# A decoder layer on eight cores: the tail's second normalisation made from the tokens ahead of the memory plus shares times a product of memory and weights

**Profiler page.** The page is one execution under the profiler, slowest core; times in us unless marked ns, Lnnn a source line. Parts: engine busy times, 40 slices in busy tenths (PEclk is TensorE's granted clock), DMA queues, the critical chain, the costliest instruction groups (busy, mean ns, idle before and its releaser), DMA issues.

```text
span 223.9 us, 4345 instructions; the slowest of 8 cores (222.5 to 223.9 us)
## 1 busy us (share of the span) xinstructions
PE 215.5 (96%) x1114; PEld 181.2 (81%) x1114; DVE 142.9 (64%) x324; ACT 121.6 (54%) x275; POOL 137.7 (61%) x146
## 2 busy tenths in 40 slices
PE   7599999999999999999999999999999999998995
PEld 6389888888888888888888888888888888676884
DVE  2475776575757665757884747474747477468473
ACT  2345776464646565656475656575656555155110
POOL 2426576767686979696978686868697924010500
PEclk9999999999999999999999999999999999999999
DMA  5944405784918060605050506050501010000002
GB/s 130 285 147 142 143 1 97 206 202 165 258 46 247 36 190 0 187 0 192 1 189 3 188 1 188 1 192 1 187 13 37 1 49 0 0 0 3 1 4 94
DMA packets 7609, 21.42 MB, mean 96 GB/s; under 512 B 1632, under 2 KB 2016, under 8 KB 7456
## 3 DMA queue, kind: packets, MB, share of 16 engines
q1 hardware_dynamic: 7296, 21.13, 31.6%
q10 hardware_dynamic: 288, 0.00, 0.1%
HBM read 20.61 MB, written 0.52 MB: 94 GB/s over the span
## 4 chain that ended last, share of the span: by engine, by line
PE 89%; DMA 3%; DVE 2%; ACT 2%; issue 1%; SPq 0%; POOL 0%; DVEq 0%; ACTq 0%; POOLq 0%
PE score_ps L458 19%; PE q_ps L429 6%; PE q_ps L430 6%; PE k_ps L430 6%; PE k_ps L429 6%; PE q_ps L431 6%; PE k_ps L431 6%; PE out_ps L429 3%; PE out_ps L430 3%; PE out_ps L431 3%; PE vc_ps L431 3%; PE vc_ps L430 3%; PE vc_ps L429 3%; DMA w_raw<-in_w_first 3%; PE k_ps L452 1%
## 5 line engine op out<-in xcount | busy, mean ns | idle before, releaser
L353 POOL TENSOR_TENSOR w_sp<-w_raw,w_sp 128x512 fp32r<-128x512 f32 x47 | 62.9, 1342 | 9.3 <-ACT w_sp L709 6.1
L886 DVE TENSOR_REDUCE negm<-score_ps 128x1 f32<-128x512 f32 x63 | 43.1, 690 | 33.8 <-PE score_ps L458 33.7
L743 ACT ACTIVATE E<-score_ps,negm 128x512 f32<-128x512 f32 x63 | 43.3, 691 | 25.6 <-DVE negm L886 25.4
L458 PE MATMUL score_ps<-qk 128*128 128x512 f32 x189 | 48.4, 391 | 0.0
L458 PEld LDWEIGHTS score_ps<-qk 128*128 128x128 f32 x189 | 34.4, 188 | 6.7 <-issue 0.2
L709 ACT ACTIVATE w_sp<-w_raw 128x512 fp32r<-128x512 f32 x48 | 30.0, 625 | 5.9 <-DMA w_raw<-in_w_first 5.9
L905 DVE SCALAR_TENSOR_TENSOR acc<-E,rz,acc 128x256 f32<-128x256 f32 x45 | 26.2, 582 | 8.2 <-DVE rz L893 8.2
L350 POOL TENSOR_TENSOR acc_sp<-acc,ones 128x256 fp32r<-128x256 f32 x15 | 9.2, 614 | 28.4 <-DVE acc L905 28.4
L429 PE MATMUL q_ps<-xT,w_sp 128*128 128x512 f32 x60 | 23.5, 392 | 0.0
L430 PE MATMUL q_ps<-xT,w_sp 128*128 128x512 f32 x60 | 23.5, 392 | 0.0
L431 PE MATMUL q_ps<-xT,w_sp 128*128 128x512 f32 x60 | 23.3, 389 | 0.0
(11 more groups left out here) (212 smaller groups left out, 422.4 us busy)
## 6 DMA issues: line engine op xcount, KB each, us to landing
w_raw<-in_wqkv SPq DMA_DIRECT2D x15, 768.0 KB, 5.8
wo_raw<-in_wo SPq DMA_DIRECT2D x16, 256.0 KB, 3.5
x_rows<-in_x SPq DMA_DIRECT2D x4, 256.0 KB, 5.1
W_raw<-in_WT SPq DMA_DIRECT2D x1, 1024.0 KB, 8.1
w_raw<-in_w_first SPq DMA_DIRECT2D x3, 256.0 KB, 7.6
xaw_raw<-in_xaw SPq DMA_DIRECT2D x1, 640.0 KB, 6.6
BT_raw<-in_BT SPq DMA_DIRECT2D x1, 512.0 KB, 5.8
bias_b<-in_bias SPq DMA_DIRECT2D x1, 256.0 KB, 4.7
```

Source lines behind the costliest of these rows:

```text
L353: return nc.gpsimd.tensor_tensor(dst, src, hi.bitcast(fp32), ALU.subtract)
L458: return nc.tensor.matmul(score_bank(h, t)[:, :], qk[:, h % 2, 0, fq, t * P:(t + 1) * P], qk[:, h % 2, 1, fk, :], start=start, stop=stop)
L743: nc.scalar.activation(E[:, h % 2, t], score_bank(h, t)[:, :], ACT.Exp, bias=negm[:, h % 2, t:t + 1], accum_out=zsum[:, h % 2, t:t + 1])\
L886: nc.vector.tensor_reduce(negm[:, h % 2, t:t + 1], score_bank(h, t)[:, :], AX.X, ALU.max, negate=True).then_inc(max_ready, 1)
```

**Old kernel.**

| what | before |
|---|---|
| time, median of 3 runs | 224.62 us (224.58 to 252.86) |
| time of the profiled execution | 225.54 us |
| its span on the slowest core (core 3) | 223.9 us |
| spans of the 8 cores | 222.5 to 223.9 us |
| TensorE busy over the span | 215.5 us, 96% |
| VectorE, ScalarE, GpSimd busy | 142.9, 121.6, 137.7 us |
| chain that ended last, share of TensorE | 89% |
| mean granted TensorE clock of core 3 | 0.999 |

**Computes.**

```python
def _layernorm(x, axis=-1, eps=1e-05):
    m = jnp.mean(x, axis=axis, keepdims=True)
    v = jnp.var(x, axis=axis, keepdims=True)
    return (x - m) / jnp.sqrt(v + eps)
...
x = x + attention(_layernorm(x), w_qkv, w_o)          # 16 heads of 128, width 512
x = x + memory_attention(_layernorm(x), ctx, mask)    # 64 memory tokens, width 512
x = x + router_layer(_layernorm(x), W, bias, rw1, rb1, rw2, rb2, A, B, gates)
...
# memory_attention(h, mem, mask)
attn = softmax(where(mask, h @ mem.T / sqrt(512), -1e30))
out = where(any(mask), attn @ mem, 0)
...
# router_layer(x, ...)
h = jax.nn.silu(x @ rw1.T + rb1)                      # 64 wide
logits = (h @ rw2.T + rb2)[:, :16] + gates
topv, topi = jax.lax.top_k(logits, 2)
coeff = zeros_like(logits).at[rows, topi].set(softmax(topv))
base = x @ W.T + bias
xa = jnp.einsum('ni,eri->ner', x, A)                  # 16 experts x rank 16 = 256 factors
out = base + jnp.einsum('ner,eor->no', xa * coeff[:, :, None], B)
```

**Patch.** The tokens' centred rows ahead of the memory (c1) are turned and split, and c1 times the factor and hidden weights (320 columns) is formed in rows of tokens. In the tail, ahead of the first turn, a new product of the memory with those weights and with itself is made (64 x 384). The memory is now centred and turned in the head loop (`turn_memory`, in head 6, through the bank of the key projection) instead of being loaded turned. After the memory's softmax, the shares are scaled, turned and split, and shares times that product are added to the rows; so factors and hidden row don't use the tokens with the readout. The second variance is the first, plus twice the sum of shares times scores, plus shares times (shares times memory times memory). The readout is added to the centred rows, turned and split for the base product with W only. The hidden rows pass tanh in rows and are then turned. The experts' coefficients multiply the factors in rows and the result is turned and split. All `keep_warm` products of the tail are gone. The lines are a cut of the diff; of ScalarE and VectorE the removed lines are mostly left out. Left out too: the memory's mean and centring on VectorE in heads 3 to 6, the mean's column in `mx_sp`, other banks for the pieces of the output, and rb1 loaded to all partitions.

```diff
-        x1T = E[:, (LAST - 1) % 2, 0:NK, 0:OWN]
+        c1T = xT[:, :, :, OWN:SQ]
...
-            inverse_roots(rstd[:, 0:NTO], var_eps[:, 0:NTO], rstd_ready)
-            for t in range(NTO):
-                pool.wait_ge((first_centred, second_centred)[t], 2)
+            for t in range(NTO):
+                pool.wait_ge(var_ready, NTO + 3 + t)
+                inverse_roots(rstd[:, t:t + 1], var2_eps[:, t:t + 1], rstd_ready)
+            for t in range(NTO):
+                pool.wait_ge(rows_ready, t + 1)
                 nc.gpsimd.tensor_tensor(x_rows[:, t], x_rows[:, t], bias_b[:, :], ALU.add).then_inc(biased, 1)
...
+            def turn_memory():
+                pe.wait_ge(mem_centred, 1)
+                for k in range(NK):
+                    mm = nc.tensor.transpose(k_ps[:, k * M:(k + 1) * M], mem[:, k * P:(k + 1) * P], ident[0:M, 0:M])
+                mm.then_inc(memT_done, 1)
...
+            def memory_factors():
+                pe.wait_ge(ffn_split, 2 * NK)
+                pe.wait_ge(v_copied, NH)
+                pe.wait_ge(consts_ready, 1)
+                for k in range(NK):
+                    for i, (fm, fx) in enumerate(((HI, HI), (HI, LO), (LO, HI))):
+                        mm = nc.tensor.matmul(mx_ps[0:M, 0:XM], xaw_sp[:, fm, k, XW:XM], xaw_sp[:, fx, k],
+                                              start=(k == 0 and i == 0), stop=(k == NK - 1 and i == 2))
+                mm.then_inc(mx_done, 1)
+            def memory_scores(t):
+                def part(k, fc, fx, start, stop):
+                    return nc.tensor.matmul(ms_ps[t][:, 0:M], c1T[:, fc, k, t * P:(t + 1) * P],
+                                            xaw_sp[:, fx, k, XW:XM], start=start, stop=stop)
+                pe.wait_ge(c1_hi, t + 1)
                 nc.tensor.matmul(ms_ps[t][:, 0:M], ones[0:1, :].bitcast(fp32), pen[0:1, :], start=True, stop=False)
-            idle_ps = score_ps[2]
-            keep_warm(idle_ps, 3)
+                for k in range(NK):
+                    part(k, HI, HI, False, False)
+                    part(k, HI, LO, False, False)
+                pe.wait_ge(c1_split, t + 1)
+                for k in range(NK):
+                    mm = part(k, LO, HI, False, k == NK - 1)
+                mm.then_inc(ms_done, 1)
+            def rows(t, of):
+                for k in of:
+                    for i, (fc, fx) in enumerate(((HI, HI), (HI, LO), (LO, HI))):
+                        nc.tensor.matmul(row_ps[t][:, 0:XW], c1T[:, fc, k, t * P:(t + 1) * P], xaw_sp[:, fx, k, 0:XW],
+                                         start=(k == 0 and i == 0), stop=False)
+            def turn_shares(t):
+                pe.wait_ge(p_ready, t + 1)
+                nc.tensor.transpose(eT_ps[t][0:M, 0:P], mem_e[:, t], ident[:, :]).then_inc(eT_done, 1)
+            def share_products(out_ap, t, rhs, start):
+                at = slice(t * P, (t + 1) * P)
+                nc.tensor.matmul(out_ap, eT_sp[:, HI, at], rhs(HI), start=start, stop=False)
+                nc.tensor.matmul(out_ap, eT_sp[:, HI, at], rhs(LO), start=False, stop=False)
+                pe.wait_ge(eT_split, t + 1)
+                return nc.tensor.matmul(out_ap, eT_sp[:, LO, at], rhs(HI), start=False, stop=True)
+            def share_sums(t):
+                pe.wait_ge(mx_split, 1)
+                pe.wait_ge(eT_hi[t], 1)
+                pe.wait_ge(cross_ready, t + 1)
+                share_products(ms_ps[t][:, M:2 * M + 2], t, lambda f: mx_sp[:, f, XW:XM + 2], True)                    .then_inc(with_memory, 1)
+            def share_rows(t):
+                share_products(row_ps[t][:, 0:XW], t, lambda f: mx_sp[:, f, 0:XW], False).then_inc(rows_done, 1)
+            def share_reads(t):
+                share_products(read_ps[t][:, :], t, lambda f: mem_sp[:, f], True).then_inc(read_done, 1)
+            memory_factors()
             for t in range(NTO):
                 pe.wait_ge((first_centred, second_centred)[t], 1)
                 turn_tile(score_ps[t], centred[:, t]).then_inc(tail_turned, 1)
-                keep_warm(idle_ps, 2 * (1 - t))
-            for t in range(NTO):
-                pe.wait_ge(x1_copied[t], 1)
-                for k in range(NK):
-                    mm = nc.tensor.matmul(ms_ps[t][:, 0:M], x1T[:, k, t * P:(t + 1) * P], memT[:, k],
-                                          start=False, stop=(k == NK - 1))
-                mm.then_inc(ms_done, 1)
-            for t in range(NTO):
-                keep_warm(idle_ps if t == 0 else vc_ps, 2)
-                pe.wait_ge(mem_e_ready, t + 1)
-                nc.tensor.transpose(eT_ps[t][0:M, 0:P], mem_e[:, t], ident[:, :]).then_inc(eT_done, 1)
-            for t in range(NTO):
-                at = slice(t * P, (t + 1) * P)
-                pe.wait_ge(eT_hi[t], 1)
-                for f in (HI, LO):
-                    nc.tensor.matmul(read_ps[t][:, :], eT_sp[:, HI, at], mem_sp[:, f], start=(f == HI), stop=False)
-                pe.wait_ge(eT_split, t + 1)
-                nc.tensor.matmul(read_ps[t][:, :], eT_sp[:, LO, at], mem_sp[:, HI], start=False, stop=True)\
-                    .then_inc(read_done, 1)
-            keep_warm(idle_ps, 3)
-            for t in range(NTO):
-                pe.wait_ge((first_centred, second_centred)[t], 2)
+            memory_scores(0)
+            memory_scores(1)
+            rows(0, range(NK // 2))
+            turn_shares(0)
+            rows(0, range(NK // 2, NK))
+            turn_shares(1)
+            share_sums(0)
+            share_rows(0)
+            share_sums(1)
+            rows(1, range(NK))
+            share_rows(1)
+            share_reads(0)
+            share_reads(1)
+            def second_turn(t):
+                pe.wait_ge(c2_ready, t + 1)
                 turn_tile(out_ps[t], centred[:, t]).then_inc(tail_turned, 1)
...
-            def factor(bank, columns, k, fw, fx, start, stop):
-                return nc.tensor.matmul(bank, xaw_sp[:, fw, k, columns], x2T[:, fx, k, :], start=start, stop=stop)
             pe.wait_ge(ffn_split, NFFN)
+            second_turn(0)
+            second_turn(1)
             pe.wait_ge(x2_hi, 1)
             base_high(0, range(NK // 2))
-            hidden_ps, hidden = score_ps[0][0:RH, 0:OWN], slice(ER, XW)
-            pe.wait_ge(x2_hi, NTO)
-            for k in range(NK):
-                factor(hidden_ps, hidden, k, HI, HI, k == 0, False)
-                factor(hidden_ps, hidden, k, LO, HI, False, False)
-            pe.wait_ge(rstd_ready, NTO + 3)
-            for t in range(NTO):
-                mm = nc.tensor.transpose(rrow_ps[0:RH, t * P:(t + 1) * P], rstd[:, t:t + 1].to_broadcast([P, RH]),
-                                         ident[:, :])
-            mm.then_inc(rrow_done, 1)
-            pe.wait_ge(x2_split, NTO)
-            for k in range(NK):
-                mm = factor(hidden_ps, hidden, k, HI, LO, False, k == NK - 1)
-            mm.then_inc(hid_done, 1)
-            def first_factors(a, of):
-                for k in of:
-                    for i, (fw, fx) in enumerate(((HI, HI), (LO, HI), (HI, LO))):
-                        mm = factor(score_ps[2][:, a * OWN:(a + 1) * OWN], slice(a * P, (a + 1) * P), k, fw, fx,
-                                    k == 0 and i == 0, k == NK - 1 and i == 2)
-                return mm
-            first_factors(0, range(NK))
-            first_factors(1, range(NK // 2))
+            pe.wait_ge(h_ready, 1)
+            for t in range(NTO):
+                mm = nc.tensor.transpose(hT_ps[:, t * P:(t + 1) * P], h_rows[:, t], ident[:, :])
+            mm.then_inc(hT_done, 1)
+            base_high(0, range(NK // 2, NK))
             pe.wait_ge(hT_ready, 1)
             for t in range(NTO):
                 mm = nc.tensor.matmul(lg_ps[:, t * NE:(t + 1) * NE], hT[:, t * P:(t + 1) * P], rw2T[:, :],
                                       start=True, stop=True)
             mm.then_inc(lg_done, 1)
-            first_factors(1, range(NK // 2, NK)).then_inc(xa_done, 1)
-            base_high(0, range(NK // 2, NK))
+            pe.wait_ge(x2_split, 1)
             base_low(0)
-            for t in range(NTO):
-                pe.wait_ge(coeff_ready, t + 1)
+            pe.wait_ge(x2_hi, NTO)
+            pe.wait_ge(mean2_ready, NTO)
+            base_high(1, range(NK))
+            pe.wait_ge(x2_split, NTO)
+            base_low(1)
+            base_high(2, range(NK // 2))
+            for t in range(NTO):
+                pe.wait_ge(wx_ready, t + 1)
                 for a in range(NA):
-                    mm = nc.tensor.transpose(out_ps[t][:, a * P:(a + 1) * P], coeff[:, t, a * P:(a + 1) * P],
-                                             ident[:, :])
-                mm.then_inc(coeffT_done, 1)
-            for piece in range(1, len(Y_PIECES)):
-                base_high(piece, range(NK))
-                base_low(piece)
```

(211 more changed lines are left out.)

126 lines of the change are left out of this document (28 added, 98 removed).

**After the run.** The kernel now needs 5.0% more time.

The changed kernel takes 236.57 us (median of 4 runs, 235.18 to 236.92) against 224.60 us before: 12 us more, ratio 1.0496 with a 95% interval of 1.046 to 1.0532. The ratios in this text leave single disturbed runs out, so they need not equal the ratio of the medians.

The account below looks back on a forecast made before the run. TensorE was taken to bound the heads, and a dependent chain to the router's logits, then packed TensorE, the tail. +3.4 - 1.7 + 0.3 = +2.0, taken as +1.4 for overlap: 226.0 us, range 222.8 to 230.0.

Parts of the forecast that it names:

- the strongest way to a clear loss: Tail, reads to base products: clock halves in some 3 us without filler, 233 us; slower by over 2% had 0.17.
- The full-clock sum: Whole kernel: +3.4 to the logits, -1.7 behind them, +0.3 in the heads, +2.0 us in sum.
- to the router's logits: Tail up to the logits: the longer dependent chain ends at about 215.6 us, 3.4 later than 212.24.
- behind the logits: Tail after the logits: packed TensorE loses six factor products (0.81) and four base products (0.93), 1.7 us less.
- the heads: Heads: bound by TensorE, whose chain gains only the memory's transposes, an estimated 0.3 us.
- overlap that did not come: Tail: waits taken in series may overlap, so +1.4 us was taken in place of +2.0.
- each tile's scores: Tail: 24 score products at 0.12 us replace 16; the second scores come at about 201.6 us.
- from the turned shares to the first read: Tail: second tile's shares turned near 205 us, the first read at about 209.
- From the first read to the logits: Tail: centring, turns, copies, tanh, hidden rows, base products and logits lead from about 209 to about 215.6 us.
- the moved products: Tail: six factor products (0.81 us) and four base products (0.93) now stand ahead of the logits.
- TensorE's fixed order: Tail: holds second tile's rows (1.8 us), sums and both reads until its shares are turned, near 205 us.
- the router's small steps: Tail, behind the logits: they stay hidden; no size given.

Follow-up runs that it names:

- one and two of three places mended: Changed kernel with its 24 score products at 384 columns in place of 64: 235.01 us; the same with 8 late fillers added: 234.03 us.

**Why the prediction was wrong.**

Forecast were 226.0 us, 222.8 to 230.0, and no change beyond 2% as the likeliest. Measured were 236.57 us, 5% slower. The main cause is TensorE's granted clock: in the tail it fell from 2.4 to 1.2 GHz on all eight cores for 10 to 24 us each, where the kernel before held 2.4 GHz to its last product. Of the 11.4 us by which the slowest core's span grew, the clock has 8.1 and the longer chain of work 3.3, worked out from tails in which the clock held. A kernel with the whole change in which wider score products and 12 fillers (products of ones that nothing reads) held the clock on every core took 230.8 us.

- **The step that failed: the sum stood at full clock, and the fall had a small chance and a wrong place.** The prediction priced the removed fillers at nothing and named a fall, as the strongest way to a clear loss, between the memory's reads and the base products, with 233 us. That stretch does lose the clock (four cores fell anew there; with 8 fillers in it none did). But the first fall came some 9 us earlier, at 200 to 203 us, in the memory's scores, for which the prediction names no risk. Fillers in the late stretch alone left 235.8 us. The price in the sentence was too small too: 8 us of products behind the stretch were counted, while up to 24 us ran at half clock.
- **A busy TensorE lost the clock.** On the slowest core it was busy 2.6 of the 3.0 us just ahead of the fall and had waited 0.4 us in 6.4. With the 24 score products at 384 columns in place of 64 no core lost the clock between 200 and 206 us; with 64 all eight did. So the waits, which both kernels have, didn't decide there, but the wider products. They also take 0.9 us more for each tile, and which of the two counts is open.
- **Removal and addition go together.** The kernel before without its 14 fillers also lost the clock on all eight cores, and yet took only 227.6 us beside 224.9. Its clock was low for 6.7 to 13.6 us, that of the changed kernel for 10 to 24, and each such microsecond cost less: 0.25 us against 0.34 on the cores with the longest falls, as the tail before waits more on VectorE and ScalarE (at 1.2 GHz TensorE was busy 3.9 of 6 us in it, and 12.56 of 12.60 in the changed one). Even in the changed tail slow products are partly hidden. From the second tile's scores to the end of the reads TensorE took 13.4 us at half clock with hardly a wait and 8.8 us at full clock with waits. Why the low clock lasts longer in the changed tail is open.
- **The full-clock sum had the right sign and was too small.** Measured where the clock held, with the fillers' share taken out: to the router's logits 21.6 us from the end of the self attention against 16.9, so +4.7 where the forecast had +3.4; behind the logits -1.4 (8.1 us against 9.5) where it had -1.7; the heads 0 to 0.2 where it had +0.3. The sum is +3.3 to 3.5 us; the forecast was +2.0, and then +1.4 for overlap that did not come. The mis-sized terms: each tile's scores took 0.36 + 1.46 us with its penalties' products, which I had left out (they are 0.7 us in sum), and from the turned shares to the first read it was 4.6 us where the forecast had about 4. From the first read to the logits the forecast's terms add up to 6.7 us, and 6.5 were measured. With the clock held, the change would have taken about 228 us, an estimate from 224.6 and these 3.3 to 3.5 us, and so inside the range.
- **Right:** the moved products, TensorE's fixed order holding the first read until the second tile's rows were done, and the router's small steps staying hidden.

**What to carry to other kernels.**

Filler products that nothing reads are part of a tail's timing: before removing them, price the products behind them at half clock. Here each microsecond at 1.2 GHz made the tail 0.25 us longer where TensorE often waited, and 0.34 us where it was packed. When a change brings long runs of narrow products, check the granted clock in stretches of one microsecond on every core; a high busy share doesn't show that it holds. If it falls on some cores only, mending one place moves the time little (here to 235.0 and 234.0 us with one and two of three places mended, 230.8 us with all three), because the slowest core still falls at the next one.
